# Phase two of a Mamba block with experts: two expert products ahead of the next projection, and the norm of a result one body later

## The diff under test

TensorE makes the first two expert products of a chunk ahead of the projection of the next chunk, not behind it. VectorE no longer does moments and norm of the result of chunk c at the end of body c: it takes the moments at the start of body c+1, then adds the first two pairs of chunk c+1, then writes the normed result of chunk c, and only then takes up the residual of chunk c+2. After the last body the last result is normed on its own. No operation is added or left out but one wait.

```diff
@@ TensorE
             def body(c, slot):
                 more = exists(c, 1)
+                pairs(c, slot, 0, range(0, 2))
                 if more:
                     project(c + 1)
-                pairs(c, slot, 0)
+                pairs(c, slot, 0, range(2, EP))
 
                 pe.wait_ge(router_step, LINKS * (c + 1))
                 for t in range(TT):
@@ VectorE
             def body(c, slot):
                 more = exists(c, 1)
+                first = isinstance(c, int) and c == 0
+                if not first:
+                    dve.wait_ge(added, ADDS * c)
+                    moments(1, c - 1, 1 - slot)
+                hold(dve, router_step, LINKS * (c + 1), spare2)
+                add_pairs(c, slot, 0, range(0, 2))
+                if not first:
+                    norm(1, c - 1, 1 - slot, result)
                 if more:
                     residual(c + 1, 1 - slot)
                     moments(0, c + 1, 1 - slot)
-                add_pairs(c, slot, 0)
+                add_pairs(c, slot, 0, range(2, EP))
                 if more:
                     norm(0, c + 1, 1 - slot, v)
                 add_pairs(c, slot, 1)
@@
                 add_biases(c, slot, 1)
-                dve.wait_ge(added, ADDS * (c + 1))
-                moments(1, c, slot)
-                norm(1, c, slot, result)
@@
             gate(1, 1)
             run(dve, body)
+            dve.wait_ge(added, ADDS * NCH)
+            moments(1, NCH - 1, (NCH - 1) % 2)
+            norm(1, NCH - 1, (NCH - 1) % 2, result)
```

## The program it belongs to

```python
def reference(...):
    x = L0_attn_x                                     # (4, 2048, 256) float32
    x = _layernorm(x + _L0_attn_ref(x, ...))          # two directions of a selective scan, then a projection with out_proj_w
    x = _layernorm(x + _L0_ffn_ref(x, ...))
    return x

def _L0_ffn_ref(inputs, gate_w, gate_b, expert_w, expert_b):
    x = inputs.reshape(-1, D)                         # D = 256, 8192 tokens
    gate_probs = softmax(x @ gate_w.T + gate_b)       # 10 gates, 8 of them true experts
    weights, selected = top_k(gate_probs, 2)
    ...                                               # weights of true experts, made to sum to 1: combine_w (tokens x 8)
    expert_out = einsum('td,edh->teh', x, expert_w) + expert_b[None, :, :]
    out = einsum('te,teh->th', combine_w, expert_out)
    return out.reshape(...)
```

## Baseline

| | |
|---|---|
| time, median of 3 | 4084.93 us (4073.02 to 4085.05) |
| the profiled execution's own time | 4073.5 us |
| span of its trace | 4071.7 us |
| PE busy over the span | 3550.3 us (87%) |
| DVE busy | 3572.0 us (88%) |
| 3640 to 3940 us (phase two alone), PE busy | 283.77 us of 300.00 |
| the same stretch, DVE busy | 198.43 us |
| granted TensorE clock there | 0.97 |

### One profiled run, no edit

The page is one execution under the profiler, slowest core; times in us unless marked ns, Lnnn a source line. Parts: engine busy times, 40 slices in busy tenths (PEclk is TensorE's granted clock), DMA queues, the critical chain, the costliest instruction groups (busy, mean ns, idle before and its releaser), DMA issues. The chain is left out here.

```text
span 4071.7 us, 57029 instructions
## 1 busy us (share of the span) xinstructions
PE 3550.3 (87%) x18464; PEld 2396.1 (59%) x18464; DVE 3572.0 (88%) x3179; ACT 2988.0 (73%) x5882; POOL 3159.6 (78%) x1469
## 2 busy tenths in 40 slices
PE   6889898988888988888898989888888669999998
PEld 3566666666665666656666666666665555555554
DVE  0899999999999999999999999999999956666666
ACT  4898889889998999899989988989898731111110
POOL 1899999999999999999999999999999930000000
PEclk9999999989999999999999999999998979999999
DMA  4566677666767666666667666665666652111210
GB/s 142 195 228 225 211 235 242 236 230 228 235 219 234 238 239 230 227 236 225 221 230 240 240 233 223 226 232 203 235 213 220 213 188 88 62 62 63 91 38 16
DMA packets 343972, 793.46 MB, mean 195 GB/s; under 512 B 31960, under 2 KB 159456, under 8 KB 338432
## 3 DMA queue, kind: packets, MB, share of 16 engines
q1 hardware_dynamic: 343680, 789.95, 57.2%
HBM read 710.15 MB, written 79.69 MB: 194 GB/s over the span
## 5 line engine op out<-in xcount | busy, mean ns | idle before, releaser
L1159 POOL TENSOR_TENSOR c_sb<-state,c_sb 128x1024 f32<-128x1024 f32 x1024 | 2397.9, 2373 | 68.5 <-DVE state L1076 68.0
L635 PEld LDWEIGHTS y_ps<-ident,c_sb 128*128 128x128 f32 x8192 | 975.9, 146 | 412.3 <-issue 245.3
L635 PE MATMUL y_ps<-ident,c_sb 128*128 128x128 f32 x8192 | 1109.5, 282 | 58.1 <-POOL c_sb L1159 55.8
L893 ACT ACTIVATE decay<-delta,neg_a 128x1024 f32<-128x1024 f32 x912 | 1036.0, 1140 | 156.1 <-DVE state L1076 147.6
L1076 DVE TENSOR_TENSOR_SCAN state<-decay,carry,u_ps 128x1024 f32<-128x1024 f32 x456 | 1058.1, 2339 | 20.0 <-PE u_ps L625 9.2
L1076 DVE TENSOR_TENSOR_SCAN state<-decay,u_ps 128x1024 f32<-128x1024 f32 x456 | 1031.7, 2280 | 20.1 <-PE u_ps L625 9.0
L883 ACT ACTIVATE dxs<-dxT,bT 128x128 f32<-128x128 f32 x2688 | 819.4, 390 | 3.1
L1054 DVE TENSOR_TENSOR u_ps<-dx,u_ps 128x1024 f32<-128x1024 f32 x576 | 697.9, 1212 | 60.9 <-PE u_ps L597 59.7
L625 PE MATMUL u_ps<-ident,dxs 128*128 128x128 f32 x2688 | 395.5, 295 | 213.3 <-DVE state L1076 140.0
L1351 POOL TENSOR_SCALAR rs<-mv 128x4 f32<-128x4 f32 x32 | 7.3, 228 | 718.1 <-DVE mv L1524 718.1
L552 PE MATMUL work<-win,tap_diag 128*128 128x512 f32 x1024 | 496.9, 603 | 35.9 <-ACT delta L837 21.9
(11 more groups left out here) (134 smaller groups left out, 3836.2 us busy)
## 6 DMA issues: line engine op xcount, KB each, us to landing
c_sb<-bc_rows SPq DMA_DIRECT2D x1024, 512.0 KB, 6.1
decay<-bc_rows SPq DMA_DIRECT2D x112, 512.0 KB, 4.0
win<-xi_all SPq DMA_DIRECT2D x24, 1030.0 KB, 8.2
xi_all<-io SPq DMA_DIRECT2D x64, 256.0 KB, 4.2
y_half<-ys SPq DMA_DIRECT2D x64, 256.0 KB, 4.8
z_all<-io SPq DMA_DIRECT2D x64, 256.0 KB, 5.7
y_fwd<-y_half SPq DMA_DIRECT2D x64, 256.0 KB, 6.1
y_all<-ys SPq DMA_DIRECT2D x64, 256.0 KB, 4.6
```

The source lines that it names most:

```text
L635: last = nc.tensor.matmul(y_ps[:, k * P:(k + 1) * P], c_sb[:, r % CRING, k * P:(k + 1) * P], ident[:, :], is_transpose=True, start=(n == 0 ...
L893: nc.scalar.activation(decay[:, s % DECAYS, :], delta[:, g % 2, :], ACT.Exp, scale=neg_a[:, unit_of(u)[2], m, n:n + 1]).then_inc(decay_rea ...
L1159: nc.gpsimd.tensor_tensor(out=c_sb[:, s % CRING, :], in0=state[:, s % RING, :], in1=c_sb[:, s % CRING, :], op=ALU.mult).then_inc(hc_ready, 1)
```

## On the chip

About level: a run takes 0.44% less time than it did.

| | before | after |
|---|---|---|
| median of 6 runs each | 4080.07 us (4073.02 to 4085.05) | 4062.43 us (4055.84 to 4067.41) |
| ratio, with 95% interval | | 0.9956 [0.9941, 0.9972] |
| span of the trace | 4071.7 us | 4059.2 us |
| from the turned rows of chunk 1 to the end | 732.0 us | 711.4 us |

The last line leaves phase one out, whose length scatters: the same product starts at 3339.66 us in the trace of before and at 3347.80 us in the one of after, with nothing changed ahead of it. Phase two alone gained 20.6 us in the traces.

What follows compares the result with a forecast made beforehand. TensorE was taken to set phase two's pace; +4 us (even bodies), -23 us (loop bodies) and -4 us (last body) sum to -23 us, part held back: 4064 us expected, 8 times in 10 between 4046 and 4090 us.

Steps and rivals of the forecast that it cites:

- The turn of the loop: VectorE's issue gap of 1.75 us per two-body pass lengthens TensorE's wait; now under the projection, six loop bodies gain 23 us.
- The two new waits: TensorE's first two expert products wait 1.66 + 0.68 us for banks; about eight even bodies lose 0.54 us each, +4 us.
- The clock: TensorE's clock drops, seemingly caused by the longer wait, go with it: 2.7 us in each of six loop bodies.
- the way in which the time would come out slower: Two new waits behind the bias products drop the clock in all 15 bodies, +24 us, about 4105 us; slower 0.13.
- The forecast for the end: The last body drops a wait of 3.0 us and its slow matmuls, -4 us.

## Looking back

### Why the prediction was right, and which of its steps were not

**The main cause.** Phase two gained because VectorE adds the first two expert products of a chunk before it builds the residual of the next one, and norms the old result between them. That took two things off TensorE's path: the wait of 1.80 us a body for the first bank (with VectorE's part alone one of 1.17 us is left, two products later), and the issue gap of 1.8 to 2.0 us on VectorE whenever its hardware loop turns, which made that wait 3.5 to 3.65 us long five times and dropped TensorE's clock each time. With VectorE's part of the change alone the kernel took 4039.96 us against 4075.42 us, 0.9908 of the time. TensorE's part works the other way: alone it took 4106.06 us, ratio 1.0071, and on top of VectorE's part it gives back about half of the gain, so that the whole change stands at 0.9956.

Why the order on VectorE matters so much stands in its own timeline. In before, it waited in every body, between moments and norm of the old result, for GpSimd's root of the variance, ahead of the residual and of the first adds:
```profile
3717.59 0.38 DVE L1524 BATCH_NORM_AGGREGATE mv<-stats 128x2 f32<-128x6 f32 x4
3719.65 1.38 DVE L1533 TENSOR_SCALAR result<-v,mv,rs 128x256 f32<-128x256 f32 x4 [1.68 <-POOL rs L1353]
```
Over phase two these waits are 26.5 us. In the changed kernel the adds of the first two pairs (2.04 us) lie in that place, and 1.6 us are left, once, behind the last body. The prediction did not count this wait.

**The turn of the loop: right.** The prediction took an issue gap of 1.75 us on VectorE, seen once per pass of the two-body loop, for the turn of the loop and gave it 4.5 us per turn, the gap and the clock. With VectorE's loop written out and nothing else changed, the kernel before took 4052.14 us in place of 4075.42 us, ratio 0.9939, and the bodies of 47.3 to 48.4 us (from the turned rows of one chunk to those of the next) all became 43.8 us. The same edit in the changed kernel gave 4059.45 us against 4062.43 us, no difference that can be told: the gap, 2.35 us in its trace, lies under TensorE's second product and the 7.1 us projection. The Trainium skill says on its page "Runtime: NRT & Kernel Launch", Instruction fetch mechanics, that "Branching breaks sequential prefetch", and that a jump to a page that isn't at hand waits for its fetch. By that rule the gap is of the taken branch and not of the operations, and the traces agree: 1.97 us ahead of the residual at a turn, none with the loop written out. That the gap is a fetch, no run here shows.

**The two new waits: right in size, their net cost too high.** The two products that now follow the small products of the biases were said to wait 1.66 and 0.68 us for the adds of the third and fourth pair of t = 3. The trace after has 1.66 us and, from start to start, 0.67 us. Moving VectorE's four gate products (2.4 us) behind its last expert add took both away, and the time fell from 4062.43 to 4030.09 us (0.9884 of the time of before in place of 0.9956). This shows where they came from. But a body without a drop grew by 0.33 us (43.80 to 44.13), not by the forecast 0.54. The forecast set new waits counted from start to start against an old one of 1.80 us from the idle column. Counted like them, the old one had cost 1.95 us: 7.11 us from the start of the three products ahead of it to the start of the fourth, less three times 1.72. That alone brings 0.54 down to 0.39 us.
```profile
3718.24 5.31 PE L1422 MATMUL pE<-w_exp,x1T 128*128 128x512 f32 x12
3725.35 1.98 PE L1422 MATMUL pE<-w_exp,x1T 128*128 128x512 f32 x4 [1.80 <-DVE v L1608]
```

**The clock: the step that failed.** The sum let the clock drops go with the long waits. That the pair of short waits would bring drops of its own, in every body, was told only as the way in which the time would come out slower, at 4105 us. What came was between the two: of the 15 bodies behind the first 7 hold a drop in the changed kernel, none of them the last body, and the kernel before has 7 as well (five at the turns, one in a body of 45.6 us, one in the last body). The expert products have the same mean length in both traces, 611 ns, and 597 ns with VectorE's part alone, where the granted clock is 1.00 from 3370 to 3980 us. What a drop costs did fall: at the turns about 2.8 us (a body of 48.3 us against 43.8, less the gap of 1.75), here mostly 0.7 to 1.0 us (44.86 to 45.15 us against 44.13), as the first product is slow in a time in which the second would wait for its bank anyway; once it was 2.4 us (46.67 against 44.28 for a body with the same first wait of 1.80 us). So the five intervals with a turn gained 15.8 us and not 23, 3.2 us each in place of 3.9, and they were five and not six. The other eight lost 4.9 us, near the forecast of 4, but only 2.6 of it is the waits (44.13 against 43.80 us, eight times); the rest is the clock.

That short waits can do this agrees with the Trainium skill, page "TensorE: Matmul & The Clock Gate", section "A second HAM failure mode: psum-queue depth-cycling", which tells of short idle times between groups of matmuls that move the clock between its two levels. Here one wait of 1.80 us a body never dropped it (fourteen bodies of the kernel before, with VectorE's loop written out), while pairs of waits, 1.62 to 1.83 us and 0.67 us with one product between them, did in 7 of 14. A single wait can do it too: in the kernel before, one of 1.89 us was followed by a drop.

**A gain that wasn't in the sum.** The first interval, from the turned rows of chunk 1 to those of chunk 2, fell from 42.94 to 36.95 us. In before, the projection of chunk 1 waited 4.94 us for the gated rows of the start, and then took 9.65 us in place of 7.17:
```profile
3348.16 9.65 PE L1387 MATMUL pO<-w_out,yg 128*128 128x256 f32 x32 [4.94 <-DVE yg L1515]
```
After, two expert products fill that wait:
```profile
3356.22 7.17 PE L1387 MATMUL pO<-w_out,yg 128*128 128x256 f32 x32 [0.70 <-DVE yg L1516]
```
These 6.0 us made up for most of what the five turns fell short of; without them the two traces would differ by 14.6 us. They need both parts: with VectorE's part alone the interval is 42.93 us, with TensorE's alone 40.89. The forecast for the end, -4 us, came out at -3.8 us.

**The sum of the trace.** -6.0 at the start, -15.8 at the turns, +4.9 in the other bodies, -3.8 at the end: -20.6 us before rounding, and -17.6 us in the medians. The forecast summed to -23 us, kept 2 of it back, and started from 4084.93 us, the median of three runs of before, where six give 4080.07. So that 4064 us came so near to 4062.43 is in part luck: a gain that was not seen stood against clock drops that did not go, and a start 4.9 us too high against a gain forecast too large.

### What to carry to other kernels

A change in the order of two engines is two changes: for each, ask which buffer its new first operation needs and what frees it. Here the reordered VectorE took the wait away by itself, and the reordered TensorE moved its first product to where its bank was not yet free. Where every second pass of a body is longer by the same amount, look for an issue gap on an engine at the turn of its loop, and put work that nobody waits for behind the turn, or write that loop out. Count a wait on TensorE with what the matmuls behind it take: here a wait 1.75 us longer cost 4.5 us. And look for what an engine waits for inside a norm: adds that are ready can be put between its moments and its use of the root.

### What the runs showed of the hardware

- A turn of VectorE's loop of two bodies holds it up by about 2 us (9.6 us over five turns in before, 11.7 us over five in after; single ones of 1.97 and 2.35 us stand above); with the loop written out the gap is not there, and the 16 bodies in a row show no other of this kind at that place.
- The clock can drop behind a wait of 1.6 to 1.8 us: 0.50 over 3575.00 to 3578.50 us in the changed kernel, behind the small bias products and a wait of 1.80 us. A lone wait of 1.80 us behind large products left it at 1.00 in 14 bodies out of 14 (VectorE's loop written out). One of 1.89 us in the kernel before, also behind large products, was followed by 0.57 over 3953.50 to 3957.00 us, with 1.00 over the 5.6 us up to 3951.60. Whether the small bias products ahead of the wait matter, or only the second wait close behind, was not tried: moving the gate products took both waits away at once.
